# Order of the weighted values, the third score pair and the context projections in a pipelined attention kernel

**Profiler page.** How to read it: one execution, slowest core, us unless ns; L and a number is a source line. 1 busy time by engine, 2 the same in 40 slices (tenths; PEclk the granted TensorE clock), 3 DMA queues, 4 the chain that set the end, 5 groups by cost and what they waited for, 6 DMA issues and landing times.

```text
span 606.0 us, 11453 instructions
## 1 busy us (share of the span) xinstructions
PE 584.7 (96%) x3892; PEld 471.1 (78%) x3892; DVE 488.5 (81%) x1301; ACT 383.2 (63%) x804; POOL 342.6 (57%) x373
## 2 busy tenths in 40 slices
PE   6999999999999999999999998899999999999996
PEld 5776776777776776776876876699899898999986
DVE  5678899999999999999999978578898755547354
ACT  3577877786776776777777766565444544545452
POOL 3777999988989988888888884240110101011000
PEclk9999999999999999999999999999999999999999
DMA  8510110110110110110100000000000021010111
GB/s 299 174 36 2 36 36 1 36 35 1 36 37 2 36 35 3 35 36 2 36 2 1 1 1 2 1 1 1 2 0 1 25 79 36 1 35 0 35 36 36
DMA packets 20033, 18.28 MB, mean 30 GB/s; under 512 B 5136, under 2 KB 18960, under 8 KB 19984
## 3 DMA queue, kind: packets, MB, share of 16 engines
q1 hardware_dynamic: 19568, 17.50, 9.1%
q10 hardware_dynamic: 416, 0.14, 0.1%
HBM read 13.45 MB, written 4.19 MB: 29 GB/s over the span
## 4 chain that ended last, share of the span: by engine, by line
PE 70%; POOL 14%; DVE 10%; issue 2%; ACT 2%; DMA 1%; SPq 0%; DVEq 0%; ACTq 0%; POOLq 0%
PE bank L443 17%; PE bank L427 16%; PE bank L267 16%; PE bank L390 6%; PE bank L375 5%; POOL rr L1332 5%; POOL prob L1345 4%; DVE prob L696 2%; POOL lnT_lo L1308 2%; PE bank L325 1%; PE bank L352 1%; DVE probT L703 1%; DMA sq<-in_w_lat 1%; POOL kc L1338 1%; PE bank L416 1%
## 5 line engine op out<-in xcount | busy, mean ns | idle before, releaser
L1124 ACT ACTIVATE prob<-prob,mn 128x512 f32<-128x512 f32 x128 | 93.0, 727 | 34.5 <-DVE mn L696 34.5
L1345 POOL TENSOR_SCALAR prob<-prob,rden 128x512 f32<-128x512 f32 x128 | 106.8, 849 | 13.4 <-DVE rden L709 13.3
L1252 ACT ACTIVATE prob<-bank,vecs_sb 128x512 f32<-128x512 f32 x72 | 49.6, 689 | 90.1 <-PE bank L427 89.5
L1436 POOL TENSOR_TENSOR x_all<-x_all,row_b 128x1024 f32 x8 | 19.5, 2432 | 143.0 <-DVE qk L848 143.0
L696 DVE CUSTOM_DVE_ANT_0 prob<-bank,maskb 128x512 f32<-128x512 f32 x128 | 84.2, 686 | 18.8 <-PE bank L267 18.3
L864 DVE TENSOR_TENSOR h_lo<-prob,h_hi 128x512 fp32r<-128x512 f32 x72 | 56.7, 789 | 49.9 <-ACT h_hi L1257 48.6
L443 PE MATMUL bank<-w_hi,h_hi 128*128 128x256 f32 x288 | 82.5, 286 | 0.5 <-ACT h_hi L1257 0.5
L375 PE MATMUL bank<-vecs_sb,prob 128*128 128x128 f32 x512 | 73.8, 275 | 8.2 <-issue 4.5
L443 PE MATMUL bank<-w_hi,h_lo 128*128 128x256 f32 x288 | 81.3, 282 | 0.0
L443 PE MATMUL bank<-w_lo,h_hi 128*128 128x256 f32 x288 | 81.2, 282 | 0.0
L1332 POOL TENSOR_TENSOR rr<-ss,neg_half 128x16 f32<-128x16 f32 (+1 forms) x32 | 74.8, 2337 | 2.7
(11 more groups left out here) (158 smaller groups left out, 1504.3 us busy)
## 6 DMA issues: line engine op xcount, KB each, us to landing
x_all<-in_x SPq DMA_DIRECT2D x16, 256.0 KB, 2.8
out<-x_all SPq DMA_DIRECT2D x7, 512.0 KB, 3.0
c_in<-in_ctx_in SPq DMA_DIRECT2D x16, 192.0 KB, 2.9
x_all<-in_w SPq DMA_DIRECT2D x2, 1152.0 KB, 13.4
c_in<-in_ctx_in SPq DMA_DIRECT2D x15, 64.0 KB, 3.2
sq<-in_w_lat SPq DMA_DIRECT2D x1, 768.0 KB, 7.1
prob<-in_w_ctx SPq DMA_DIRECT2D x1, 512.0 KB, 8.0
mask_all<-in_mask SPq DMA_DIRECT2D x1, 512.0 KB, 8.8
```

Source lines behind the costliest of these rows:

```text
L1124: act.activation(prob[:, u, :], prob[:, u, :], ACT.Exp, bias=mn[:, u:u + 1], scale=-1.0, accum_out=den[:, u:u + 1]).then_inc(e_done, 1)
L1252: act.activation(h_raw[m % 3], bank[4 + m % 3][:, :], ACT.Gelu, bias=vh[:, 4 + m:5 + m]).then_inc(gelu_done, 1)
L1345: pool.tensor_scalar(prob[:, u, :], prob[:, u, :], rden[:, u:u + 1], 1.0, ALU.mult, ALU.mult).then_inc(p_ready, 1)
```

**Old kernel.**

| what | value |
|---|---|
| median time | 608.32 us (608.21 to 608.38) |
| the profiled execution | 607.86 us, span 606.0 us |
| TensorE matmuls busy | 584.7 us (96%) |
| VectorE busy | 488.5 us (81%) |
| ScalarE busy | 383.2 us (63%) |
| GpSimd busy | 342.6 us (57%) |
| weighted values | 512 matmuls, 62.1 us busy, 385 ns each |

**Reference program.**

```python
xn = layernorm(x, ln_x_g, ln_x_b)              # context
ln = layernorm(latents, ln_l_g, ln_l_b)
q = ln @ Wq.T
kv = jnp.concatenate([xn @ Wkv.T, ln @ Wlkv.T], axis=1)
...
qn = rmsnorm(q, qn_g) * SCALE
kn = rmsnorm(k, kn_g)
attn = jnp.einsum('bhid,bhjd->bhij', qn, kn)
attn = jnp.where(full_mask[:, None, None, :], attn, -jnp.finfo(attn.dtype).max)
attn = jax.nn.softmax(attn, axis=-1)
out = jnp.einsum('bhij,bhjd->bhid', attn, v)
...
return out @ Wo.T + bo
```

**Modification.** In each of the 14 steady passes the second half of the weighted values moves up to stand right behind the first half, the third score pair comes after both, and the two context projections follow it one after the other. In the last pass, which has no projections, the second half of the weighted values moves ahead of the third score pair.

```diff
                 scores(t, 2)
                 weighted_values(t - 1, 0)
+                weighted_values(t - 1, 1)
+                scores(t, 4)
                 project_ctx(t + 1, 0)
-                scores(t, 4)
-                weighted_values(t - 1, 1)
                 project_ctx(t + 1, 1)
                 project_v(t + 1)
                 scores(t, 6)
...
             scores(B - 1, 2)
             weighted_values(B - 2, 0)
+            weighted_values(B - 2, 1)
             scores(B - 1, 4)
-            weighted_values(B - 2, 1)
             scores(B - 1, 6)
```

**Outcome.** Run time stayed within half a per cent, up by 0.28%.

The changed kernel takes 609.71 us (median; 609.13 to 611.63) against 608.23 us before (607.38 to 608.90, executions of the same comparison). The ratio is 1.0028, 95% interval 1.0021 to 1.0034: a small but clear loss of about 1.7 us. The profiled execution of the new kernel has a span of 607.8 us, 1.8 us more than before.

A forecast was written before the change was run, and what follows sets the result against it. A ring of waits through TensorE, VectorE and GpSimd was taken to set the steady pass, untouched by the change; steady passes cost nearly nothing, the last pass 0.3 us, a sum of about zero: 608.6 us, range 606.3 to 611.3.

The forecast's parts named there:

- I allow 0.3 us there: Last pass, without projections: the third score pair starts later by a whole half of the weighted values, priced at 0.3 us.
- GpSimd's low part of the latents: Steady pass: TensorE idles 0.31 us at 207.29 us until GpSimd writes this, closing a chain of waits that sets the pass.
- The second half waits 0.2 to 0.3 us: Weighted values, each of 14 steady passes: a new TensorE wait for VectorE's last even copy of transposed probabilities, 0.2 to 0.3 us.
- The idle time of 0.31 us ahead of the latent projection swallows this wait: Steady pass: TensorE's existing 0.31 us of idling absorbs nearly all of the new 0.2 to 0.3 us.
- The fifth mask starts some 0.45 us later: Steady pass, VectorE: the third score pair's mask moves from 196.34 to near 196.8 us, delaying the context keys' square sums.
- 0.9 us of slack: Steady pass: delayed square sums end at 201.84 us, GpSimd takes them at 202.70 us, so the period holds.
- The strongest way to slower: Steady passes: new wait and later masks overrun the 0.31 us by 0.2 us in each of 14, giving 611.1 us; slower 0.30.

**Why the prediction was right or wrong.**

The forecast was no change (608.6 us, most of the chance within 0.2%), and the kernel became 0.28% slower, 609.71 us; the time lies inside the range that was given. The steady passes did come out at nothing, but as a gain in some and a loss in others, which the forecast had not in it: that part of the hit was luck. The main cause of the loss is the last attention pass. There VectorE idles 3.11 instead of 1.39 us until the third score pair is there, because that pair now comes behind both halves of the weighted values. With the move in the last pass alone the kernel took 610.16 against 608.28 us (ratio 1.0028, the same as the whole change); with the moves in the steady passes alone it took 608.52 us (ratio 1.0000).

- *"In the last pass the third pair moves later by a whole half of the values; I allow 0.3 us there."* This is the term that was mis-sized. The delay was seen and its length was right, but its price was taken to be a small part of it. It was paid nearly in full, about 1.7 us (3.11 minus 1.39 is 1.72), of the 1.9 us that a half of the values takes. With only half of the second half moved, VectorE idled 2.24 us and the kernel took 609.24 us, ratio 1.0016. The sign was in the sum; 0.3 instead of 1.7 us made the difference between no change and slower. No row of the last pass had been read: VectorE already waited 1.39 us for this very pair there, and what the pair came later was added to that wait.
- *GpSimd's low part of the latents, for which TensorE stands idle 0.31 us, and not TensorE itself, sets the steady pass.* So it is in the pass that was read (191 to 208 us), but that was taken for all 14. In the kernel before, TensorE waits for the low part in four passes only, as the list of waits from 55 to 340 us shows (engine, line, releaser: us in total, times, longest):

```profile
PE bank L267 <- POOL lnT_lo L1308: 1.3, 4, 0.3
```

  In the last six passes it doesn't wait there at all; its one stop there is ahead of a probability transpose, 0.51 to 0.54 us before the change and 0.89 to 0.91 us after it.
- *The second half waits 0.2 to 0.3 us for VectorE's last even copy, in each of 14 passes.* The size is right for the pass that was read, 0.23 us; the number of passes is not. After the change TensorE's matmuls stand idle for it once in that list, and its weight loads wait for it in five passes (the last line of the list after the change, below):

```profile
PE bank L390 <- DVE probT L703: 0.2, 1, 0.2
```

- *The idle time of 0.31 us ahead of the latent projection swallows this wait.* Right that the wait costs nothing in this pass, wrong in how. The idle time is still there (0.32 us after). TensorE got the wait back inside the stretch: from the first half of the weighted values to the value projection it takes 7.42 us before (191.69 to 199.11) and 7.40 us after (191.57 to 198.97). The score pair takes 0.13 us less from its start to the next group's (1.03 and 0.90 us), and the two context projections, which now follow each other, 0.19 us less (2.64 and 2.45 us). With the halves and the projections each in one piece, TensorE's weight loads are held up half as often at the start of such a group, which fits, though no run shows it to be the reason. The list of waits before:

```profile
PEld bank L325 <- issue: 10.0, 26, 0.4
...
PEld bank L390 <- issue: 9.5, 26, 0.4
```

  and after the change:

```profile
PEld bank L325 <- issue: 4.8, 13, 0.4
PEld bank L390 <- issue: 4.7, 13, 0.4
...
PEld bank L390 <- DVE probT L703: 2.2, 5, 0.7
```

- *The fifth mask starts some 0.45 us later, and 0.9 us of slack remain at GpSimd.* Right: measured from the start of each pass's latent projection (184.53 before, 184.42 us after) the mask is 0.39 us later, and some 0.7 us of slack remain in the pass that was read, which takes 22.80 us (184.42 to 207.22) against 22.76 before (184.53 to 207.29). In six others, from 220 us on, the slack fell from 0.72 to 0.09 us. There VectorE's fourth normalising operation runs beside GpSimd's scaling and takes 0.72 to 0.80 us instead of 0.41, and the last six passes became 0.58 us longer together. The first eight became 0.57 us shorter; why they did stays open.
- *The strongest way to slower, 0.2 us in each of 14 passes.* Not what happened. With the steady passes alone changed the ratio is 1.0000 (0.9991 to 1.0009), which leaves at most 0.04 us a pass in the mean (0.0009 times 608.28, over 14). The last six came to 0.1 us each (0.58 over 6), and the first eight gave that back.

How near the steady pass is to its limit: the change also lets the third pair pass the first context projection there, so it starts only 0.36 to 0.81 us later after the first half of the values (3.60 to 4.05 us instead of 3.24), against 1.72 us later in the last pass (3.60 instead of 1.88). With the pair left behind that projection it starts 1.73 us later in most steady passes too (4.97 us), and the kernel took 636.71 us, 2.0 us more in each. So the steady passes together forgave the small delay, and not the one of the last pass; in six of them the small one had already used up the slack.

**What to carry to other kernels.**

A steady pass and the pass that drains the pipeline are two stages, and one edit gave them two different delays. In the steady passes the third pair lost the second half of the values but won a projection, came 0.4 to 0.8 us later, and cost nothing in sum; in the last pass there was no projection to win, it came 1.7 us later, and nearly all of that was paid. With the longer delay in the steady passes too, each of them cost 2.0 us. So work out the delay in each stage by itself, and read the rows of the last pass before a term for it is written down. Look at who already waits there for what is being moved: here the wait that existed grew by nearly the whole delay. Where a wait hides in slack, say how much is left, and read more than one steady pass: the one read here had 0.7 us left, six others 0.1 us, and the sum of zero was a gain and a loss.

**What the runs showed of the hardware.**

GpSimd's scaling slows VectorE's normalising. With the score pair moved too far, three of VectorE's four 128x256 operations took 0.81, 0.78 and 0.78 us, each while one of GpSimd's three scalings ran (188.93 to 191.04 us, 0.70 to 0.73 us each; the shortest in the kernel before is 0.69 us); the fourth started after them and took 0.40 us. In the changed kernel all four take some 0.40 us in the steady passes up to 200 us; in six passes from 220 us on the fourth falls beside the scaling and takes 0.72 to 0.80 us. VectorE's scaling of the queries and keys (128x1024) in turn slows GpSimd: in the changed kernel, in the pass that was read, the one scaling that runs beside most of it takes 1.66 us and the three together 3.01 instead of 2.11 us.

The Trainium skill, SBUF — State Buffer, section "Who interferes with whom", says that VectorE and GpSimd share one pair of SBUF ports under an exclusive lock; when VectorE runs in a mode that needs this pair, the first to issue holds it for its whole instruction while the other is blocked. The 0.78 us operations, which keep step with GpSimd's 0.70 to 0.73 us, agree. One thing does not fit: in the changed kernel the four normalising operations (197.92 to 199.29 us) ran at 0.40 us each inside a single GpSimd power over 128x16 elements that lasted from 196.49 to 199.42 us, so that long instruction did not hold VectorE off.
